# Four inner buffers instead of two between the gelu and its two halves in a mixture-of-experts stage

### What does this kernel compute?

```python
diff = x[:, :, None, :] - keys
dist2 = jnp.sum(diff * diff, axis=-1)
logits = -dist2 + jnp.einsum('bld,ed->ble', x, rw) + rb
topv, topi = jax.lax.top_k(logits, TOP_K)          # 4 of 16
w = jax.nn.softmax(topv, axis=-1)
hidden = jax.nn.gelu(jnp.einsum('bld,efd->blef', x, w1) + b1, approximate=False)
exp_out = jnp.einsum('blef,edf->bled', hidden, w2) + b2
sel = jnp.take_along_axis(exp_out, topi[..., None], axis=2)
return jnp.sum(w[..., None] * sel, axis=2)
```

### What does the change do?

The inner layer gets two more buffers of 128 x 512 float32, in memory of their own. Step i writes and reads buffer i mod 4, and the gelu of step i waits for the low half of step i-4 where it waited for that of step i-2. The two old buffers stay where they are; nothing else is moved.

```diff
+        hid_extra = sb("hid_extra", [P, 2, S])
...
-        hid1 = at([P, 2, S], F32)
+        hid1 = [at([P, S], F32) for _ in range(2)] + [hid_extra[:, k, :] for k in range(2)]
...
                             act.wait_ge(rs["f_h"], i + 1)
-                            if i >= 2:
-                                act.wait_ge(rs["f_lo"], i - 1)
-                            av(hid1[:, i % 2, :], score[i % 3][:], ACT.Gelu, bias=b1F[:, e * FT1 + f:e * FT1 + f + 1]) \
+                            if i >= 4:
+                                act.wait_ge(rs["f_lo"], i - 3)
+                            av(hid1[i % 4], score[i % 3][:], ACT.Gelu, bias=b1F[:, e * FT1 + f:e * FT1 + f + 1]) \
                                 .then_inc(rs["f_gelu"], 1)
...
-                            v.tensor_tensor(hl[:, j % 3, :], hid1[:, j % 2, :], hh[:, j % 3, :], ALU.subtract) \
+                            v.tensor_tensor(hl[:, j % 3, :], hid1[j % 4], hh[:, j % 3, :], ALU.subtract) \
                                 .then_inc(rs["f_lo"], 1)
...
-                        g.tensor_scalar(hh[:, i % 3, :], hid1[:, i % 2, :], 1.0, 1.0, ALU.mult,
+                        g.tensor_scalar(hh[:, i % 3, :], hid1[i % 4], 1.0, 1.0, ALU.mult,
                                         ALU.mult).then_inc(rs["f_hi"], 1)
```

### What does the profiler show before the change?

The page is one execution under the profiler, slowest core; times in us unless marked ns, Lnnn a source line. Parts: engine busy times, 40 slices in busy tenths (PEclk is TensorE's granted clock), DMA queues, the critical chain, the costliest instruction groups (busy, mean ns, idle before and its releaser), DMA issues.

```text
span 1476.0 us, 22289 instructions
## 1 busy us (share of the span) xinstructions
PE 1273.0 (86%) x6827; PEld 765.8 (52%) x6827; DVE 1007.2 (68%) x2587; ACT 777.8 (53%) x1537; POOL 596.8 (40%) x1007
## 2 busy tenths in 40 slices
PE   8899999997776577999888989999977665889997
PEld 3344566543334355777633445664433343657775
DVE  6676544557776768888765765445577766688887
ACT  1555344336776455656525553443277764656664
POOL 4223211117786453444522242010177864434443
PEclk8999999999999799999988999999999997999999
DMA  6000000000000011111100000000000000111111
GB/s 255 1 1 1 1 1 1 1 1 1 2 2 1 15 58 43 44 44 43 46 29 1 2 1 1 1 1 1 1 1 1 2 1 22 57 37 44 44 44 43
DMA packets 18152, 32.93 MB, mean 22 GB/s; under 512 B 1726, under 2 KB 6386, under 8 KB 17906
## 3 DMA queue, kind: packets, MB, share of 16 engines
q1 hardware_dynamic: 18034, 31.51, 6.9%
HBM read 30.45 MB, written 1.05 MB: 21 GB/s over the span
## 4 chain that ended last, share of the span: by engine, by line
PE 59%; DVE 13%; issue 12%; POOL 12%; ACT 4%; POOLq 0%; DVEq 0%; ACTq 0%
POOL shared_acf L1646 6%; PE low_banks L802 4%; PE low_banks L929 4%; PE bank L776 3%; PE low_banks L931 3%; PE low_banks L930 3%; PE low_banks L853 2%; PE bank L763 2%; PE bank L862 2%; PE low_banks L849 2%; PE low_banks L789 2%; PE low_banks L723 2%; PE bank L622 2%; PE bank L824 2%; PE low_banks L919 2%
## 5 line engine op out<-in xcount | busy, mean ns | idle before, releaser
L1680 POOL TENSOR_SCALAR hidden_r<-shared_bd 128x512 fp32r<-128x512 f32 x256 | 184.2, 721 | 224.9 <-ACT shared_bd L1141 222.2
L1519 DVE TENSOR_TENSOR hidden_r<-shared_bd,hidden_r 128x512 fp32r<-128x512 f32 x256 | 187.7, 747 | 54.5 <-POOL hidden_r L1680 54.4
L1646 POOL TENSOR_SCALAR shared_acf<-shared_acf,drin 128x512 bf16<-128x512 f32 x256 | 182.7, 714 | 87.0 <-DVE drin L1494 68.2
L1127 ACT ACTIVATE shared_acf<-shared_bd 128x512 f32<-128x512 int8 x256 | 160.1, 627 | 94.9 <-POOL shared_acf L1646 88.5
L885 PE MATMUL low_banks<-cb,shared_acf 128*128 128x128 bf16 x1024 | 108.8, 235 | 95.5 <-DVE shared_bd L1486 53.4
L1141 ACT ACTIVATE shared_bd<-low_banks,small 128x512 f32<-128x512 f32 x172 | 118.5, 689 | 127.7 <-DVE hidden_r L1519 101.0
L885 PEld LDWEIGHTS low_banks<-cb,shared_acf 128*128 128x128 bf16 x1024 | 75.4, 105 | 166.7 <-POOL shared_acf L1646 87.4
L929 PE MATMUL low_banks<-hidden_r,weights_r 128*128 128x512 f32 x256 | 108.9, 425 | 35.0 <-DVE shared_acf L1532 18.9
L1416 DVE CUSTOM_DVE_ANT_0 low_banks<-low_banks,cb 128x128 f32<-128x128 f32 (+3 forms) x256 | 119.0, 519 | 25.1 <-PE low_banks L723 24.9
L1486 DVE COPY shared_bd<-low_banks 128x512 bf16<-128x512 bf16 x256 | 105.5, 415 | 30.2 <-PE low_banks L885 28.9
L931 PE MATMUL low_banks<-hidden_r,weights_r 128*128 128x512 f32 x256 | 101.6, 397 | 0.0
(11 more groups left out here) (262 smaller groups left out, 3103.4 us busy)
## 6 DMA issues: line engine op xcount, KB each, us to landing
w1F<-in_f_w SPq DMA_DIRECT2D x40, 256.0 KB, 2.7
w2F<-in_f_w SPq DMA_DIRECT2D x40, 256.0 KB, 2.7
X<-in_x SPq DMA_DIRECT2D x4, 256.0 KB, 3.3
wBk<-in_b_wk SPq DMA_DIRECT2D x1, 1024.0 KB, 8.5
out<-shared_acf SPq DMA_DIRECT2D x4, 256.0 KB, 3.3
cf<-in_const_f SPq DMA_DIRECT2D x1, 968.0 KB, 11.9
cb<-in_const_b SPq DMA_DIRECT2D x1, 864.0 KB, 13.9
small<-in_w_small SPq DMA_DIRECT2D x1, 709.0 KB
```

The lines of the kernel that those rows point to most:

```text
L1127: av(Ed[:, j % 4, :], y8[:, j % 4, :], ACT.Exp, scale=1.0 / GRID, accum_out=dsum[:, j % 4:j % 4 + 1]).then_inc(rs["d_exp"], 1)
L1519: v.tensor_tensor(hl[:, j % 3, :], hid1[:, j % 2, :], hh[:, j % 3, :], ALU.subtract) \
L1646: g.tensor_scalar(Pb[:, j % 4, :], Ed[:, j % 4, :], drin[:, j % 4:j % 4 + 1], 8.0, ALU.mult, ALU.add).then_inc(rs["d_p4"], 1)
L1680: g.tensor_scalar(hh[:, i % 3, :], hid1[:, i % 2, :], 1.0, 1.0, ALU.mult, ALU.mult).then_inc(rs["f_hi"], 1)
```

### How long did it take before?

| | |
|---|---|
| time, median of 3 runs | 1474.92 us |
| the profiled execution: time, span | 1477.75 us, 1476.0 us |
| TensorE matmul busy over the span | 1273.0 us (86%) |
| VectorE busy | 1007.2 us (68%) |
| ScalarE busy | 777.8 us (53%) |
| GpSimd busy | 596.8 us (40%) |
| TensorE in 600 to 640 us, in the middle of the first experts' stage | 40.00 of 40 us, granted clock 1.00 |
| VectorE, ScalarE, GpSimd there | 34.80, 23.64, 19.35 us |
| TensorE in 560 to 600 us, nearer to that stage's start | 33.11 of 40 us, granted clock 0.96 |

### Did it help?

The edit saved 0.82% of the run time.

The changed kernel takes 1461.06 us, the median of 4 runs (1459.46 to 1463.76), against 1473.82 us for the kernel before in the same comparison (4 runs): a ratio of 0.9918, 95% interval 0.9894 to 0.9942. It is 12.8 us faster by the medians, about 1 us past the low end of the forecast range. The profiled executions have spans of 1462.0 and 1476.0 us, 14.0 us apart.

The account below looks back on a forecast made before the run. TensorE was taken to set the pace where the experts' stage runs steadily. Of perhaps 8 us gained near the stage's end in both rounds it kept a third, about 3 us, forecasting 1472 us, range 1462 to 1479.

Parts of the forecast that it names:

- the loop's turn: Experts' stage, inner layer: gelu 0.69, high half about 0.72, low half 0.75, hand-overs 0.2 us more, against TensorE's 2.8.
- slack: Experts' stage: ScalarE's gelu wait for the low half, 36.5 us of 100, was said to cost nothing where it runs steadily.
- TensorE sets the pace: Steady part of the experts' stage: six matmuls a step take about 1.4 us, 2.8 us for two steps.
- TensorE's waits: From 600 to 700 us, TensorE's weight load was said to wait for the low half only 2.3 us.
- The ceiling of 21 us for both rounds: Experts' stage: most the change could gain, from TensorE's 10.4 us wait for the low half in the first round.
- the stage's end: Near the experts' stage's end: about seven 0.7 us gelus leave the first round's chain, 5 us, perhaps 8 in both rounds.
- The feared loss: Experts' stage: overlapping halves lengthen the low half 0.1 us on 256 steps, about 1482 us; chance 0.17 slower by over 0.3%.

### Why was the prediction wrong?

It forecast 1472 us, within 0.3% of before as the likeliest case, and the kernel took 1461.06, 0.8% less.

- **The main cause of the gain.** In the middle of the experts' stage the kernel before was held by the loop of its two buffers, not by TensorE: eight of its steps took 12.04 us, and 11.44 us after the change. That is 4.5 us over the 64 middle steps of each round, and 9.0 of the 14.0 us between the profiled spans. With four buffers but the gelu's wait put back alone, eight steps took 12.02 us and the kernel's ratio to before was 1.0002; with three buffers it had the whole gain, 1460.68 us.

- **The step that failed: the loop's turn was mis-sized.** The prediction summed gelu, high half and low half with hand-overs to about 2.4 us for two steps, less than TensorE's 2.8, and called the rest slack. It left out that the low half takes its turn in VectorE's queue, behind an expert's add (1.10 us) and a weight's low half (up to 0.95 us). Measured, one of the two interleaved loops (every second step) had turns of 3.29, 2.64, 3.90 and 2.21 us, 12.04 us for eight steps, where TensorE's own pace is 11.44. The mean turn of 3.01 us only repeats the pace of the steps; that this loop set the pace is shown by its gelus, all 32 of which waited for a low half in the 64 middle steps, and by a run: with the add cut from 1.10 to 0.16 us and the two buffers kept, eight steps took 11.44 us, and the gelus' wait for the low half fell from 36.5 to 3.0 us of 100. The excess was VectorE's other work in the loop. The part of the weights' low halves in it was not tested by a run of its own; before the change, 16 steps near the stage's start, with two of them in place of four and as many adds, ran at 11.42 and 11.43 us for eight, which agrees with it.

- **A second misreading fed the first: "TensorE sets the pace".** The rows before showed its matmuls busy 40.00 of 40 us. But a matmul is listed at 0.39 us and the next can start after 0.23, so a stall of 0.1 or 0.2 us hides under the one before (two that started 0.36 us apart left no gap in the listing). Over the 64 middle steps the same 401 matmuls were busy 99.4% of 96.32 us before and 99.9% of 91.83 us after. The weight loads' busy share shows the difference, 73% before and 79% after. The Trainium skill, in Perfetto Trace Analysis, section Identifying the Most-Contended Engine, says that matmul busy time is no good measure of how near TensorE is to its limit and points to the weight loads' busy share; these traces agree.

- **TensorE's waits were read as too small.** The prediction held TensorE to be at its pace because in 100 us the low half released a weight load after only 2.3 us of waiting. Before the same load there were 4.6 us more, listed as issue, with no releaser named; with the buffers that fell to 0.5 us. The whole idle time before that load, 9.9 us in the 64 middle steps, fell by 6.8 to 3.1, which covers the 4.5 us gained there. The ceiling of 21 us for both rounds came from another row, the wait of the matmul itself for the low half: 10.4 us in the first round's stage, and 10.3 after. It belonged to other causes, as the prediction said of most of it; that the gain lies under this ceiling is luck.

- **The place was wrong.** The prediction counted on the stage's end, where the chain ran through low half, gelu and high half. The change took that piece out of the chain, and still the first round's steps 104 to 127 took 38.0 us, 37.8 before. GpSimd's layernorm there holds the high halves: in the changed kernel the gelu of step 117 starts at 706.10 us and its high half at 714.18. Behind the layernorm the last eight steps took 10.0 us, 10.4 before. A further 1.2 and 2.3 us came from the first 40 steps of the two rounds. In each of them 1.6 us were gained in steps 8 to 32 (51.1 us before, 49.4 after), and these go with the gelu's wait, since with the wait put back alone those steps took 51.0 us. The rest lies in the first eight steps, which varied from 17.6 to 19.0 us over the six profiles. The 2.5 us between the stages are not laid to the change: the same stretch, which no edit touches, took 514.7 to 520.5 us over the six profiles.

- **The feared loss: half right, at no cost.** The prediction named as the way to a slower kernel that high and low halves would run on top of each other and the low half would grow. They do overlap more (15.1 us in the 64 middle steps before, 23.2 after), but GpSimd's high half took the delay (715 to 814 ns), the low half stayed (748 to 743 ns), and GpSimd had the room: it was busy 48% of those steps before and 59% after.

### What carries over to other kernels?

Before a buffer's wait is called slack, sum its loop as the queues run it: everything that an in-order engine has between two links counts, over a whole period of the pattern, and not just the operations on the buffer. The mean turn in a trace can't tell whether a loop sets the pace, since every loop turns at the pace of the whole; see whether its links wait for each other at every turn, and then shorten one of them. Judge whether TensorE is at its pace by matmuls per microsecond or by its weight loads' busy share over the same steps, not by the matmuls' busy share. Once the turn fits under the pace more depth adds nothing: three buffers did what four did here.

### What did the runs show that was not expected?

The delay between GpSimd's high half and VectorE's two-input operations falls mostly on the one that starts later. In the changed kernel's timeline VectorE's add starts first and takes 0.68 us, and the high half that starts 0.13 us after it takes 1.03, against 0.61 at its shortest:

```profile
665.11 0.68 DVE L1541 TENSOR_TENSOR shared_acf<-shared_acf 128x512 f32<-128x512 f32 x1
665.24 1.03 POOL L1681 TENSOR_SCALAR hidden_r<-hid_extra 128x512 fp32r<-128x512 f32 x1 [0.60 <-ACT hid_extra L1142]
```

Over the 64 middle steps of the first round in that kernel, a high half that overlaps one of these operations by over 0.05 us takes 0.87 us on average where VectorE's starts first; VectorE's takes 0.94 us on average where the high half starts first, and 0.69 where it starts first itself. In the kernel before the high half of 668.97 us was first by 0.08 us and took 0.64, and the add took 1.09. So the earlier gelu moved part of the delay from VectorE to GpSimd: the add's mean from 600 to 680 us went from 1098 to 860 ns, the high half's from 715 to 848. The Trainium skill, in SBUF — State Buffer, section SBUF: two separate sides, says that the pair of ports the two engines share is held by the first for its whole instruction while the other is blocked; these rows agree in who waits, though the second lost 0.4 us, less than the 0.55 that was left of the first.
